# VectorE's order in one slot: the last tile's y is normalised by token ahead of m's low part

## The chip, the cores and the metric

The kernel runs on one core of a Trainium2 chip. The metric is device time in microseconds of that core, for one execution. The kernel before takes 620.37 us, the median of 3 runs (620.33 to 620.63).

## The reference

The input x has 8 batches of 1024 tokens with 256 channels (D), so 8192 tokens. A small product of silu(c) with wmod gives six rows for each batch: shift, scale and gain for an attention part (sa, ca, ga) and for a feed-forward part (sb, cb, gb). The gains are kept at least 0.25 away from zero. Then:

```
h = layernorm(x) * (1 + ca) + sa
q, v = h @ Wq.T, h @ Wv.T                  # 16 heads of 16 channels
state[t] = lam * state[t-1] + v[t]         # one decay for each head, along the tokens of a batch
y = layernorm(q * state) * gamma + beta
x = x + ga * ((y * silu(h @ Wg.T)) @ Wo.T)
m = layernorm(x) * (1 + cb) + sb
drive = square(relu(m @ W_fc.T)) @ W_proj.T     # 256 -> 1024 -> 256
x = x + gb * spikes(drive) / 5                  # spikes: a count from 0 to 5, five thresholds on drive
```

Products are computed to nearly fp32: each operand is split in a high part (rounded to fp32r) and a low part (the rest), and three products are summed (high with high, high with low, low with high).

## The kernel before

**Tiles and slots.** The 8192 tokens are 16 tiles (NT) of 512 tokens (T); a batch is two tiles. The work is software-pipelined over slots s = 0 to 16, after a prologue. In slot s a tile is handled in each stage: tile s+4 has its statistics of x taken, tile s+3 is normalised and modulated to h (stage X), tile s+2 goes through the value, query and gate products, the scan and the second layer norm, that of y (stage A), tile s+1 through the output product, the residual and the third layer norm, that of m (stage B), tile s through the feed-forward products, and tile s-1 is turned to spikes and stored (stage E). In slot 13 these are tile 15, the last one, for y, tile 14 for m, tile 13 for the feed-forward products and tile 12 for the spikes; stage X is empty, and so is the reload of Wo, which only even slots have.

**Order.** Every engine has its own function `slot(s, p)` that writes its instructions in a fixed order; the engines meet in semaphores alone. An instruction that waits holds up all that is behind it on its engine.

**Two ways through a layer norm.** y and m are computed with channels on the partitions, but their statistics need tokens there. Most tiles go to tokens and back by DMA through memory. A few, listed in `BACK` (L238), go back by TensorE instead: VectorE normalises by token into `by_token` (`normalise_by_token`, L905, its four instructions at L914), TensorE turns the eight blocks back to channels in PSUM (`turn_back`, L1215, transposes recorded as matmuls at L1229), and ScalarE reads them there (`affine_y`, L706). For y these are tiles 0 and 1, which are normalised in the prologue by calls outside of the slots, and tile 15. So inside the slots the branch of `goes_back("y", s)` is taken in slot 13 only. For m they are tiles 0 and 15; the m of tile 14, in slot 13, goes by DMA (`m_to_memory`, `m_to_channels`, L359 and L367).

**The orders in slot 13 that matter here.**
- VectorE (L1049): spikes of tile 12, mixed with the scan and q*state of tile 15 and the residual and m statistics of tile 14; statistics and moments of y of tile 15 (L1099 to L1101); low part of hidden chunk 7 (`chunk_low`, L1112; chunk 6 ahead of it); `m_low` of tile 14 (L1119), which waits for ScalarE's `m_high`; then `normalise_by_token("y")` of tile 15 (L1125). The next slot begins with `gated` (L1056, its instruction at L986), the spikes of tile 13 (L935, L938) and `z_low`.
- GpSimd (L540): low parts of hidden chunks 3 to 5, `inverse_std("y")` (L486, instructions at L488 and L491), which signals `rstd_ready`, and `add_count` (L512, its instruction at L516), a 128x1024 addition of tile 12.
- TensorE (L1338): gate product of tile 15, hidden chunks 6 and 7, y turned to tokens (`y_to_tokens`), the first half of tile 13's projection, 48 matmuls (`project(s, 0)`, L1258, recorded at L1250), `turn_back("y")` of tile 15, which waits for `by_token_normed`, and the second half, again 48 matmuls (`project(s, 1)`). Slot 14 begins with hidden chunks 0 to 2 of tile 14 (recorded at L1203), which need m_hi and m_lo.
- ScalarE (L742): hidden chunks, `modulate_m` (L694) when the DMA has brought m of tile 14, `m_high` (L701), then `affine_y` of tile 15.

Of the kernel before, what the change touches and what calls it, by code (L numbers as in the profile page):

```python
# [73 lines left out]
def adaln_block(nc, x_tok, x_ch, w_qvg_t, w_o_t, w_fc_t, w_proj_t, vectors, c_t, w_mod, out_tok):  # L74
# [15 lines left out]
    with ExitStack() as ctx:  # L90
        def sb(name, shape, dt=F32):
            return ctx.enter_context(nc.sbuf_tensor(name, shape, dt))
# [31 lines left out]
        y = sb("y", [P, H, T])  # L124
# [90 lines left out]
        S, X, A, B, E = 4, 3, 2, 1, -1  # L215

        def live(s, stage):

            return not isinstance(s, int) or 0 <= s + stage < NT
# [26 lines left out]
        def goes_back(k, s):  # L246

            return isinstance(s, int) and (k, s + TILE[k]) in BACK

        def starts(s):  # L250

            return isinstance(s, int) and s == 0
# [17 lines left out]
        def y_tokens(s):  # L270

            return pair[1] if isinstance(s, int) and s == -2 else drive if before(s) else pair[0]
# [37 lines left out]
        def over_blocks(row, blocks=C):  # L310
            return row[:, :].unsqueeze(1).to_broadcast([P, blocks, D])
# [513 lines left out]
        def _(dve):  # L825
# [46 lines left out]
            def stats_settled(k, s):  # L872
                wait(dve, stats_ready[k], s + (S if k == "x" else TILE[k]) + 1)

            def moments_of(k):

                for c in range(C):
                    last = nc.vector.bn_aggr(moments[k][:, :, c], stats[k][:, c, :])
                last.then_inc(moments_ready[k], 1)
# [25 lines left out]
            def normalise_by_token(k, s, p):  # L905

                t = s + TILE[k]
                order, _ = BACK[k, t]
                dve.wait_ge(rstd_ready[k], t + 1)
                if order > 2:  # L910
                    dve.wait_ge(turned_back, order - 2)
                for c in range(C):
                    source = xt[:, t % 2, c, :] if k == "x" else y_tokens(s)[:, c * D:(c + 1) * D]
                    last = nc.vector.tensor_scalar(by_token[:, order % 2, c, :], source, moments[k][:, 0, c:c + 1],  # L914
                                                   moments[k][:, 1, c:c + 1], ALU.subtract, ALU.mult)
                last.then_inc(by_token_normed, 1)
# [13 lines left out]
            def spike_pass(s, k):  # L930
                t = s + E
                if k == 0:
                    wait(dve, result_ready, t)
                    wait(dve, proj_done, t + 1)
                    last = nc.vector.tensor_scalar(count, drive[:, :], THETA[k], None, ALU.is_gt)  # L935
                else:
                    wait(dve, spike_step, STEPS * t + k)
                    last = nc.vector.scalar_tensor_tensor(count if k < STEPS - 1 else drive[:, :], drive[:, :],  # L938
                                                          THETA[k], count, ALU.is_gt, ALU.add)
                last.then_inc(spike_step, 1)  # L940
# [42 lines left out]
            def gated(s):  # L983
                t = s + B
                wait(dve, affine_ready, H * (t + 1))
                nc.vector.tensor_tensor(y[:, :, :], y[:, :, :], gate[:, :, :], ALU.mult).then_inc(z_ready, 1)  # L986

            def z_low(s):
                wait(dve, z_hi_ready, s + B + 1)
                nc.vector.tensor_tensor(z_lo[:, :, :], y[:, :, :], z_hi[:, :, :].bitcast(F32),  # L990
                                        ALU.subtract).then_inc(z_lo_ready, 1)
# [6 lines left out]
            def wo_times_gain(b):  # L998
                dve.wait_ge(wo_in, 16 * b + 16)
                dve.wait_ge(ga_in, 16 * b + 16)  # L1000
                nc.vector.tensor_tensor(raw_wo, raw_wo, over_blocks(ga_row, H), ALU.mult).then_inc(wo_scaled, 1)
# [28 lines left out]
            def last_spikes(s, p):  # L1030

                t, r = s + E, (p + E) % RING
                for c in range(C):
                    mine = y[:, :, :].rearrange("p h t -> p (h t)")[:, c * D:(c + 1) * D]
                    sums = last_block(c)[:, 0:D]
                    dve.wait_ge(block_done, c + 1)
                    for k, theta in enumerate(THETA):
                        if k == 0:
                            last = nc.vector.tensor_scalar(mine, sums, theta, None, ALU.is_gt)
                        else:  # L1040
                            dve.wait_ge(spike_step, STEPS * (t + c) + k)
                            last = nc.vector.scalar_tensor_tensor(mine, sums, theta, mine, ALU.is_gt, ALU.add)
                        last.then_inc(spike_step, 1)
                dve.wait_ge(spike_step, STEPS * (t + C))
                nc.vector.tensor_tensor(mine, mine, gb_row[:, :], ALU.mult).then_inc(last_scaled, 1)
                dve.wait_ge(last_scaled, 1)
                nc.vector.tensor_tensor(x1[:, r, C - 1, :], x1[:, r, C - 1, :], mine, ALU.add).then_inc(last_ready, 1)

            def slot(s, p):  # L1049
                if isinstance(s, int) and s == NT:  # L1050
                    last_spikes(s, p)
                    return

                last_z = live(s, B) and not live(s, A)
                if last_z:
                    gated(s)  # L1056
                if live(s, E):
                    spike_pass(s, 0)
                if last_z:
                    z_low(s)  # L1060
                if live(s, B) and not last_z:
                    gated(s)
                if live(s, E):
                    spike_pass(s, 1)
                if starts(s):
                    stats_of("x", s - 1, 1)
                if live(s, A) and not starts(s):
                    scan(s, p, [0])
                if live(s, B) and not last_z:
                    z_low(s)  # L1070
                if live(s, A) and not starts(s):
                    scan(s, p, [1])
                if starts(s):
                    stats_settled("x", s - 1)
                    moments_of("x")
                if live(s, A):
                    wait(dve, z_lo_ready, s + B + 1)
                    q_times_state(s, p)
                if starts(s):
                    ffn_gain_rows()  # L1080
                if live(s, E):
                    spike_pass(s, 2)
                    spike_pass(s, 3)
                if live(s, B):
                    attn_residual(s, p)
                    stats_of("m", s, p)
                    stats_settled("m", s)
                    moments_of("m")
                if live(s, E):
                    spike_pass(s, 4)  # L1090
                if live(s, B):
                    normalise_m(s, p)
                if live(s, E):
                    scale_count(s)
                if ends(s):
                    last_hidden(s)
                    chunk_low(s, F - 1)
                if live(s, A):
                    stats_of("y", s, p)  # L1099
                    stats_settled("y", s)  # L1100
                    moments_of("y")  # L1101
                if live(s, S):
                    stats_of("x", s, p)
                    stats_settled("x", s)
                    moments_of("x")
                if live(s, 0) and not ends(s):
                    chunk_low(s, F - 2)
                if live(s, X):
                    centre("x", s, p, 0)
                    centre("x", s, p, 1)  # L1110
                if live(s, 0) and not ends(s):
                    chunk_low(s, F - 1)  # L1112
                if live(s, X):
                    scale("x", s, 0)
                    scale("x", s, 1)
                if s % 2 == 0 and live(s, A):
                    wo_times_gain(s // 2 + 1)
                if live(s, B):
                    m_low(s, p)  # L1119
                if live(s, X):  # L1120
                    h_low(s)
                if s % 2 == 0 and live(s, A):
                    wo_low(s // 2 + 1)
                if live(s, A) and goes_back("y", s):
                    normalise_by_token("y", s, p)  # L1125
                if live(s, A) and not goes_back("y", s):
                    normalise("y", s, p)

# [331 lines left out]
```

## Time and profile before

| what | value |
|---|---|
| median of 3 runs | 620.37 us (620.33 to 620.63) |
| the profiled execution's own time | 619.36 us |
| its span, first to last instruction | 617.1 us |
| mean granted TensorE clock | 0.986 |
| TensorE busy | 581.6 us, 94% |
| VectorE busy | 496.2 us, 80% |
| ScalarE busy | 411.4 us, 67% |
| GpSimd busy | 309.0 us, 50% |

The profile is that of one execution. The span is what its trace covers; the execution's own time is 2.3 us longer. Times in rows are microseconds from the start of the span. The engines are PE (TensorE's matmuls), PEld (its weight loads), DVE (VectorE), ACT (ScalarE), POOL (GpSimd) and SP (SyncE). L914 is line 914 of the kernel before. In a timeline, matmuls overlap, so that the pace of TensorE is read from one start to the next, not from the length of one.

### The profile page before, as it was taken

The page shows a single profiled execution, that of the slowest core. Times are in us where ns is not written, and L with a number is a line of the kernel's source. Part 1 is how long each engine was busy: PE and PEld are TensorE (multiplying, and loading weights), DVE is VectorE, ACT ScalarE, POOL GpSimd, SP SyncE. Part 2 cuts the span into 40 slices and gives each one's busy share as a digit, 9 for nine tenths or more (in the row PEclk, how much of TensorE's full clock was granted, in tenths as well). Part 3 has the DMA queues.
Part 4 walks back from the last instruction along what each step waited for, and adds up shares of the span by engine and source line. Part 5 has one row for each costly group of instructions (what it writes and reads, how often), then busy time and mean ns, then how long its engine had stood idle before and what let it go on. Part 6 is the DMA issues. An engine that isn't in the chain of part 4 may idle for free.

```text
span 617.1 us, 9209 instructions
## 1 busy us (share of the span) xinstructions
PE 581.6 (94%) x3409; PEld 504.3 (82%) x3409; DVE 496.2 (80%) x869; ACT 411.4 (67%) x585; POOL 309.0 (50%) x262
## 2 busy tenths in 40 slices
PE   8987989999999999999999998999999999969996
PEld 7765878888888798888888887898978888868876
DVE  5688589799896979879797978979698997846567
ACT  4444948767785877678586867868577677645560
POOL 2664824737263474726356471636547262432445
PEclk8999999999999999999999999999999999979998
DMA  8412554646645464464645475363645463020102
GB/s 346 169 75 103 144 110 160 165 141 171 183 126 145 158 176 151 125 206 125 155 162 140 170 142 201 110 189 119 165 172 132 141 163 112 27 76 2 44 1 69
DMA packets 104653, 84.37 MB, mean 137 GB/s; under 512 B 66192, under 2 KB 91808, under 8 KB 104352
## 3 DMA queue, kind: packets, MB, share of 16 engines
q1 hardware_dynamic: 104320, 82.98, 46.0%
q8 instruction: 27, 0.44, 0.3%
q10 hardware_dynamic: 288, 0.79, 0.3%
q14 instruction: 18, 0.15, 0.1%
HBM read 46.94 MB, written 22.67 MB: 113 GB/s over the span
## 4 chain that ended last, share of the span: by engine, by line
DVE 40%; DMA 20%; ACT 14%; PE 12%; POOL 6%; issue 6%; SPq 1%; DVEq 0%; POOLq 0%; ACTq 0%
DMA m<-m_planes 9%; DMA m_planes<-by_token 8%; DVE spikes L938 5%; DVE state L946 5%; DVE z_lo L990 4%; ACT m L697 3%; DVE m_tok L925 3%; ACT h L716 3%; PE fc_ps L1203 3%; PE pair L1250 3%; DVE stats_m L869 3%; DVE spikes L935 3%; DVE h_lo L995 3%; DVE y L889 3%; ACT h_hi L726 2%
## 5 line engine op out<-in xcount | busy, mean ns | idle before, releaser
L497 POOL TENSOR_TENSOR sq_lo<-hidden_f,sq_hi 128x512 fp32r<-128x512 f32 x97 | 130.8, 1363 | 187.4 <-ACT sq_hi L667 185.5
L1250 PE MATMUL drive<-proj_hi,sq_hi 128*128 128x256 f32 x480 | 137.7, 287 | 9.9 <-DVE sq_lo L1019 9.8
L1250 PE MATMUL drive<-proj_lo,sq_hi 128*128 128x256 f32 x480 | 135.4, 282 | 0.0
L1250 PE MATMUL drive<-proj_hi,sq_lo 128*128 128x256 f32 x480 | 135.3, 282 | 0.0
L1203 PE MATMUL fc_ps<-m_hi,fc_hi 128*128 128x512 f32 x256 | 101.9, 398 | 0.9 <-ACT hidden_f L653 0.5
L1250 PEld LDWEIGHTS drive<-proj_hi,sq_hi 128*128 128x128 f32 x480 | 91.1, 190 | 13.9 <-DVE sq_lo L1019 12.7
L1203 PE MATMUL fc_ps<-m_hi,fc_lo 128*128 128x512 f32 x256 | 101.1, 395 | 0.0
L1250 PEld LDWEIGHTS drive<-proj_lo,sq_hi 128*128 128x128 f32 x480 | 91.2, 190 | 0.6
L1250 PEld LDWEIGHTS drive<-proj_hi,sq_lo 128*128 128x128 f32 x480 | 91.1, 190 | 0.0
L653 ACT ACTIVATE hidden_f<-fc_ps 128x512 f32<-128x512 f32 x128 | 74.7, 584 | 22.7 <-PE fc_ps L1203 22.6
L667 ACT ACTIVATE sq_hi<-hidden_f 128x512 fp32r<-128x512 f32 x128 | 80.7, 630 | 4.0 <-DVE hidden_f L1014 0.5
L1203 PE MATMUL fc_ps<-m_lo,fc_hi 128*128 128x512 f32 x256 | 80.4, 395 | 0.7 <-DVE m_lo L980 0.7
L660 ACT ACTIVATE hidden_f<-hidden_f 128x512 f32<-128x512 f32 x123 | 77.8, 633 | 3.9
L1203 PE MATMUL pair<-h_hi,qvg_hi 128*128 128x512 f32 x176 | 69.9, 397 | 0.0
L1203 PE MATMUL pair<-h_hi,qvg_lo 128*128 128x512 f32 x176 | 69.5, 395 | 0.0
L1203 PEld LDWEIGHTS fc_ps<-m_hi,fc_hi 128*128 128x128 f32 x256 | 48.2, 188 | 13.3 <-ACT hidden_f L653 2.3
L1203 PEld LDWEIGHTS fc_ps<-m_lo,fc_hi 128*128 128x128 f32 x256 | 47.9, 187 | 12.8 <-DVE m_lo L980 1.2
L980 DVE TENSOR_TENSOR m_lo<-m,m_hi 128x1024 fp32r<-128x1024 f32 x16 | 20.3, 1267 | 47.1 <-ACT m_hi L704 47.1
L1203 PEld LDWEIGHTS fc_ps<-m_hi,fc_lo 128*128 128x128 f32 x256 | 48.2, 188 | 9.9
L1203 PE MATMUL pair<-h_lo,qvg_hi 128*128 128x512 f32 x176 | 55.5, 396 | 0.7 <-POOL h_lo L615 0.7
L938 DVE SCALAR_TENSOR_TENSOR spikes<-drive,spikes 128x1024 f32<-128x1024 f32 x45 | 54.8, 1218 | 0.6
L697 ACT ACTIVATE m<-m,mod 128x512 f32<-128x512 f32 x28 | 21.3, 809 | 48.7 <-DMA m<-m_planes 48.7
(146 smaller groups left out, 1183.7 us busy)
## 6 DMA issues: line engine op xcount, KB each, us to landing
xt<-x_tok SPq DMA_DIRECT2D x16, 512.0 KB, 5.4
xr<-x_tok SPq DMA_DIRECT2D x16, 512.0 KB, 7.1
out_tok<-x SPq DMA_DIRECT2D x15, 512.0 KB, 4.8
h<-x_ch SPq DMA_DIRECT2D x14, 512.0 KB, 6.2
rows_x<-stat_rows_x SPq DMA_DIRECT2D x14, 512.0 KB, 4.4
m_planes<-by_token SPq DMA_DIRECT2D x14, 512.0 KB, 3.2
y_planes<-by_token SPq DMA_DIRECT2D x13, 512.0 KB, 2.8
rows_y<-stat_rows_y SPq DMA_DIRECT2D x13, 512.0 KB, 4.3
```

The costliest lines, as they stand in the source:

```text
L497: nc.gpsimd.tensor_tensor(sq_lo[:, k, :], sq[:, k % SQ, :], sq_hi[:, k, :].bitcast(F32), ALU.subtract).then_inc(sq_lo_ready, 1)
L653: nc.scalar.activation(relu[:, k % RELU, :], half(fc_ps, k % 2), ACT.Relu).then_inc(relu_ready, 1)
L660: nc.scalar.activation(sq[:, k % SQ, :], relu[:, k % RELU, :], ACT.Square).then_inc(sq_ready, 1)
L667: nc.scalar.activation(sq_hi[:, k, :], sq[:, k % SQ, :], ACT.Copy).then_inc(sq_hi_ready, 1)
L697: nc.scalar.activation(m[:, k, :], source, ACT.Identity, scale=at(SCALE_B, k, s, p, B), bias=at(SHIFT_B, k, s, p, B))\
L716: nc.scalar.activation(h[:, k, :], source, ACT.Identity, scale=at(SCALE_A, k, s, p, X), bias=at(SHIFT_A, k, s, p, X))\
L938: last = nc.vector.scalar_tensor_tensor(count if k < STEPS - 1 else drive[:, :], drive[:, :], THETA[k], count, ALU.is_gt, ALU.add)
L946: nc.vector.tensor_tensor_scan(state[:, a, k, :], lam[:, k:k + 1].to_broadcast([P, T]), half(VV, k), state[:, 1 - a, k, T - 1:T] if a else ...
L980: nc.vector.tensor_tensor(m_lo[:, r, :, :], m[:, :, :], m_hi[:, r, :, :].bitcast(F32), ALU.subtract).then_inc(m_lo_ready, 1)
L990: nc.vector.tensor_tensor(z_lo[:, :, :], y[:, :, :], z_hi[:, :, :].bitcast(F32), ALU.subtract).then_inc(z_lo_ready, 1)
L1203: last = nc.tensor.matmul(out, w[:, columns:columns + P], x, start=i == 0, stop=i == n - 1)
L1250: last = nc.tensor.matmul(out[:, c * D:(c + 1) * D], x[:, c * P:(c + 1) * P], w, start=start and i == 0, stop=stop and i == len(weights) - 1)
```

## The change

In VectorE's function of a slot, the call `normalise_by_token("y", s, p)` under `goes_back("y", s)` is moved from behind the low parts of m, h and Wo to a place ahead of them. Since the branch is taken in slot 13 alone, and neither an h nor a Wo is live there, four instructions (L914) change places with one (L980). No instruction, wait or DMA is added or removed, and no other engine's order is touched.

```diff
@@ -1115,14 +1115,14 @@
                     scale("x", s, 1)
                 if s % 2 == 0 and live(s, A):
                     wo_times_gain(s // 2 + 1)
+                if live(s, A) and goes_back("y", s):
+                    normalise_by_token("y", s, p)
                 if live(s, B):
                     m_low(s, p)
                 if live(s, X):
                     h_low(s)
                 if s % 2 == 0 and live(s, A):
                     wo_low(s // 2 + 1)
-                if live(s, A) and goes_back("y", s):
-                    normalise_by_token("y", s, p)
                 if live(s, A) and not goes_back("y", s):
                     normalise("y", s, p)
```

## Rows read from the trace of the kernel before

**Rows 1.** The page, part 1: busy time, share of the span, instructions.

```profile
PE 581.6 (94%) x3409; PEld 504.3 (82%) x3409; DVE 496.2 (80%) x869; ACT 411.4 (67%) x585; POOL 309.0 (50%) x262
```

**Rows 2.** The chain of waits, around 545: start us, us, what.

```profile
540.99 4.20 DMA m<-m_planes
...
547.85 0.04 DVE m_lo L980
...
549.00 1.91 DVE by_token L914 x4
...
550.95 1.97 PE pair L1229 x8
```

**Rows 3.** Timeline of PE: start us, us, instruction, [idle before <-releaser].

```profile
539.07 0.36 PE L1250 MATMUL drive<-proj_hi,sq_hi 128*128 128x256 f32 x1
...
544.71 0.28 PE L1250 MATMUL drive<-proj_hi,sq_lo 128*128 128x256 f32 x1
550.95 1.97 PE L1229 MATMUL pair<-ident,by_token 128*128 128x128 f32 x8 [5.96 <-DVE by_token L914]
552.57 0.56 PE L1250 MATMUL drive<-proj_hi,sq_hi 128*128 128x256 f32 x1
...
559.69 0.40 PE L1203 MATMUL fc_ps<-m_hi,fc_hi 128*128 128x512 f32 x1
```

**Rows 4.** Windows: us, PE, PEld, DVE, ACT, POOL busy, PEclk, DMA share, GB/s.

```profile
546.00:548.00 2.00, 0.00 (x0) 0.00 (x0) 0.15 (x1) 1.79 (x3) 0.00 (x0) 1.00 0.70 244
548.00:550.00 2.00, 0.00 (x0) 0.00 (x0) 2.00 (x4) 0.00 (x0) 0.00 (x0) 0.70 0.06 18
```

**Rows 5.** Timeline of DVE, slots 13 and 14.

```profile
542.39 0.69 DVE L1019 TENSOR_TENSOR sq_lo<-hidden_f,sq_hi 128x512 fp32r<-128x512 f32 x1 [0.26 <-ACT sq_hi L667]
547.85 1.23 DVE L980 TENSOR_TENSOR m_lo<-m,m_hi 128x1024 fp32r<-128x1024 f32 x1 [4.77 <-ACT m_hi L704]
549.00 1.89 DVE L914 TENSOR_SCALAR by_token<-pair,moments_y 128x256 f32<-128x256 f32 x4
554.43 1.22 DVE L986 TENSOR_TENSOR y<-y,gate 128x1024 f32<-128x1024 f32 x1 [3.55 <-ACT y L709]
559.96 1.23 DVE L935 TENSOR_SCALAR spikes<-drive 128x1024 f32<-128x1024 f32 x1 [4.30 <-PE drive L1250]
```

**Rows 6.** Timeline of POOL, slot 13: inverse_std of y, then add_count.

```profile
542.27 1.01 POOL L491 TENSOR_TENSOR moments_y<-var_eps_y,minus_half 128x4 f32<-128x4 f32 x1
543.24 2.39 POOL L516 TENSOR_TENSOR x<-x,spikes 128x1024 f32<-128x1024 f32 x1
```

**Rows 7.** Timeline of PE, prologue: y of tile 1 turned back, and what follows.

```profile
54.63 1.09 PE L1229 MATMUL drive<-ident,by_token 128*128 128x128 f32 x8
55.49 0.50 PE L1203 MATMUL fc_ps<-m_hi,fc_hi 128*128 128x512 f32 x1
```

**Rows 8.** Timeline of ACT: m_hi of tile 14, affine_y of tile 15, hidden chunk 0.

```profile
546.76 1.06 ACT L704 ACTIVATE m_hi<-m 128x1024 fp32r<-128x1024 f32 x1
552.95 1.45 ACT L709 ACTIVATE y<-pair,per_channel 128x512 f32<-128x512 f32 x2 [5.13 <-PE pair L1229]
...
561.29 0.60 ACT L653 ACTIVATE hidden_f<-fc_ps 128x512 f32<-128x512 f32 x1 [4.54 <-PE fc_ps L1203]
```

**Rows 9.** Timeline of DVE, prologue: y of tile 1 normalised by token, then m_low.

```profile
52.70 1.88 DVE L914 TENSOR_SCALAR by_token<-drive,moments_y 128x256 f32<-128x256 f32 x4
55.47 1.90 DVE L980 TENSOR_TENSOR m_lo<-m,m_hi 128x1024 fp32r<-128x1024 f32 x1 [0.90 <-ACT m_hi L704]
```

**Rows 10.** Timeline of POOL in the same stretch of the prologue.

```profile
51.70 4.58 POOL L573 TENSOR_TENSOR proj_lo<-x,proj_hi 128x2048 fp32r<-128x2048 f32 x1
```

**Rows 11.** Timeline of POOL, slot 14: add_count.

```profile
577.53 2.38 POOL L516 TENSOR_TENSOR x<-x,spikes 128x1024 f32<-128x1024 f32 x1
```

**Rows 12.** Timeline of DVE, slot 14: low part of hidden chunk 7.

```profile
577.54 2.92 DVE L1019 TENSOR_TENSOR sq_lo<-hidden_f,sq_hi 128x512 fp32r<-128x512 f32 x1 [1.13 <-ACT sq_hi L667]
```

**Rows 13.** Timeline of PE, slot 14: the projection of chunk 7.

```profile
580.51 0.39 PE L1250 MATMUL drive<-proj_hi,sq_hi 128*128 128x256 f32 x1 [0.91 <-DVE sq_lo L1019]
```

## The prediction

> **What bounds the kernel now.** I read the page first, then the chain of waits around slot 13, then the timelines of the four engines there. The page makes TensorE the busiest engine by far, 94% of the span [rows 1], so time is won where TensorE stands still or runs slowly. The timeline of PE has its longest stop late in the kernel just where the change acts: 5.96 us of idle before the turning of y of tile 15, released by DVE L914, the normalisation by token [rows 3]. The chain of waits says why that instruction came so late. It does not run through y but through m of tile 14: the DMA that brings m (540.99 to 545.19), ScalarE's m_hi, VectorE's m_low, and only then L914, because it stands behind m_low in VectorE's order [rows 2]. VectorE itself had nothing to do: after the low part of hidden chunk 7 (542.39 + 0.69 = 543.08) it sat idle for 4.77 us until m_hi came [rows 5]. The data of y had been there for most of that: GpSimd's inverse deviation, the last thing L914 needs, ended at 542.27 + 1.01 = 543.28 [rows 6].
>
> The stop has a second price. In the windows the granted clock is 1.00 until 548 and has a mean of 0.70 from 548 to 550 [rows 4], so it fell from the higher level (2.4 GHz) to the lower (1.2 GHz) after TensorE had stood still from 545 on. What follows runs slowly at first: the eight transposes take 552.57 - 550.95 = 1.62 us from start to next start, and the 48 matmuls of the projection's second half 559.69 - 552.57 = 7.12 us, against 544.71 - 539.07 = 5.64 us for 47 steps of the first half, 5.76 us with one more step of 0.12 [rows 3].
>
> **The change, part by part.** The four instructions of L914 move ahead of m_low. They issue no DMA and pass no queue but VectorE's own.
>
> 1. *When they start.* VectorE is free at 543.08, the releaser comes at 543.28. The other wait, for an older turning back, is one of the prologue. From a release to the start it was 0.03 us for m_low (m_hi ended at 546.76 + 1.06 = 547.82 [rows 8], m_low started at 547.85 [rows 5]); rounded up to 0.04, they start at 543.32. In the trace they take 1.89 us [rows 5], so they end at 545.21. They fit in the 4.77 us of idle, and cost nothing on VectorE.
>
> 2. *When TensorE goes on.* From the end of L914 (550.89) to the first transpose (550.95) it was 0.06 us, so 545.27 now. TensorE finishes the first half at 544.71 + 0.28 = 544.99, so its stop shrinks from 5.96 to about 0.3 us. The start of the transposes moves by 550.95 - 545.27 = 5.68 us.
>
> 3. *The clock.* It was still at 1.00 for the first 3 us of the long stop [rows 4], so I take it as 1.00 through a stop of 0.3 us. At that level the turning of tile 1's y took 55.49 - 54.63 = 0.86 us to the next start [rows 7], 0.76 less than 1.62. The second half then costs what the first costs, 5.76 us, 1.36 less than 7.12.
>
> 4. *The sum.* 5.68 + 0.76 + 1.36 = 7.80 us. Hidden chunk 0 of slot 14, at 559.69 before, starts at 545.27 + 0.86 + 5.76 = 551.89.
>
> **What is late next.** Three things must be there for slot 14 to move as a whole.
> m: m_low still starts at 547.85, since L914 is over by 545.21, and ends at 549.07 [rows 5]. Chunk 0 needs it at 551.89: 2.8 us to spare. This is the cover of the moved order; without it m_low would be late by 1.9 us at most and still be in time.
> y: ScalarE can take y only when m_hi is done, at 546.76 + 1.06 = 547.82; two instructions of together 1.45 us [rows 8] end at 549.30. The gating (1.22 us [rows 5]) ends at 550.55, z_hi (a copy of the same shape as m_hi, 1.06 us) at 551.65. VectorE's first spikes need the end of the projection, which came 0.27 us after the start of chunk 0, so 552.16 instead of 559.96; ScalarE's first hidden chunk moves from 561.29 to 553.49. Both engines are free by 1.6 us or more before, as they were before the change by more.
> GpSimd: add_count runs from 543.24 to 545.63 [rows 6]; the spikes need its result at 552.16.
> So TensorE alone sets the start of slot 14, and what is behind it has no DMA in its chain that starts from another clock: the whole rest moves by 7.80 us. I take the full value, since each bound here has more than a microsecond to spare.
>
> **Into the measure.** The span goes from 617.1 to 609.3 us, and the execution's own time from 619.36 to 611.56 us. The median of the runs, 620.37, is 1.01 us above that execution, and with the same distance the forecast is 620.37 - 7.80 = 612.57, rounded to 612.6 us. The smaller unknowns are the start of L914 (from 543.3 to half a microsecond later, should GpSimd's operation show its end early) and where the clock stands (both terms of step 3, within some 0.2 us): the forecast's own range is 612.1 to 613.2.
>
> **Beside GpSimd.** L914 would now run next to add_count, which starts 0.08 us ahead of it. In this trace there are operations of VectorE that lengthen next to GpSimd: m_low of the prologue takes 1.90 instead of 1.23 us [rows 9, 5] with GpSimd's L573 running from 51.70 to 56.28 [rows 10]. But in that same stretch L914, of the same size and also from PSUM, starts a microsecond after L573 and takes 1.88 us [rows 9, 10]: not lengthened. I take 1.89.
> The Trainium skill (SBUF — State Buffer, Who interferes with whom) counts tensor_scalar, which L914 is, among the operations that can take the port pair shared with GpSimd, with the one that comes second blocked until the first is done; by this the sum would be 5.5 us instead of 7.8. That the trace speaks against it holds for sources in PSUM, which the row has.
>
> **The rivals.**
> *a. L914 is held by add_count.* It would then start at 545.63 + 0.03 and end at 547.55, TensorE would go on at 547.60, 2.33 us later than in the sum. The stop would be 2.6 us, short enough for the clock by step 3. Gain 5.47 us: 614.9. For it: the lengthened m_low. Against it: L914 in rows 9. 5%.
> *b. The clock falls all the same.* The low stretch of before ran from about 549.3 to about 555.5, some 6.3 us. If one like it fell on work without a stop, it would cost half of that, 3.1 us: 615.7. Against it: the clock held for the first 3 us of the stop [rows 4]. 4%.
> *c. A tie in slot 14 turns.* The low part of chunk 7 took 2.92 us there, and not the 0.69 of rows 5, since GpSimd's add_count had started 0.01 us ahead of it and ended at 579.91 [rows 11, 12]; TensorE waited 0.91 us for it [rows 13]. A shift that is not quite the same on both engines could let VectorE go first; then the 0.91 us come on top: 611.7. For it: the margin of 0.01 us. Against it: both reach this point from the same matmuls. 9%.
> The Trainium skill (SBUF — State Buffer, Summary: rules for kernel authors) has whichever of the two issues second block fully until the first is done when VectorE has two inputs in SBUF; the row agrees, 577.54 + 2.92 being 0.55 us behind the end of add_count.
> *d. Nothing changes.* TensorE's stop would have a second cause that ends at the same time as L914, hidden behind it. The order of TensorE has only `by_token_normed` there, and slot 14 has its three margins. 2%, 620.4.
> *e. Slower: GpSimd's inverse deviation is late.* The moved instructions now make m_low wait for GpSimd, whose operation stands behind three low parts of hidden chunks. It decides from the point where L914 ends later than 550.89, so where the deviation ends after 548.96, 5.7 us later than it does. Each lengthening of the size seen in rows 12 is 2.92 - 0.69 = 2.23 us; three of them make 6.7 us, 1.0 us past that point: 621.4. Against it: 543.28 in rows 6, with such work already around it. 2%.
>
> **How the numbers follow.** The forecast has 78%, c 9%, a 5%, b 4%, d 2%, e 2%. The range from 611.4 to 614.0 holds the forecast and c, with some room on the upper side for a part of a; a, b, d and e, 13%, are left out. A measurement of this kernel can tell 0.2%, about 1.2 us, from no change. Forecast, a, b and c are all faster by more than that: 96%. Within it is d, 2%, slower is e, 2%.
>
> **What would show it.** In the profile of the changed kernel: L914 at about 543.3, taking 1.9 us, and m_low at about 547.85 as before with an idle of some 2.6 us ahead of it (step 1); the stop of PE before L1229 at about 0.3 us (step 2); PEclk at 1.00 through 540 to 560, with matmuls of the second half 0.12 us apart from the first on (step 3); slot 14's first L1203 at about 551.9, and every later instruction some 7.8 us earlier, with a span of 609.3 (step 4). L914 lengthened or starting at 545.6 would mean a; a PEclk under 0.9 anywhere after 540, b; a low part of chunk 7 of 0.7 us, c. The forecast is wrong if slot 14's first chunk waits for m_lo, or if the part from there to the end is not as long as before (617.1 - 559.69 = 57.4 us).

## The result and the profile after

The kernel after takes 610.59 us (median of 4 runs, 610.05 to 611.31) against 620.46 us of the kernel before beside it (4 runs, 620.33 to 620.63): a ratio of 0.984, 95% interval 0.982 to 0.986. It is faster, as forecast, but by 9.9 us and not by 7.8, and the time lies below the range that ended at 611.4. Its profiled execution took 611.07 us with a span of 608.8 us, where 609.3 was forecast.

In slot 13 the profile shows what the sum said. VectorE's timeline (start us, us, instruction, idle before and its releaser), answering to [rows 5]:

```profile
541.87 0.69 DVE L1019 TENSOR_TENSOR sq_lo<-hidden_f,sq_hi 128x512 fp32r<-128x512 f32 x1 [0.24 <-ACT sq_hi L667]
542.81 1.90 DVE L914 TENSOR_SCALAR by_token<-pair,moments_y 128x256 f32<-128x256 f32 x4 [0.24 <-POOL moments_y L491]
547.33 1.23 DVE L980 TENSOR_TENSOR m_lo<-m,m_hi 128x1024 fp32r<-128x1024 f32 x1 [2.62 <-ACT m_hi L704]
548.66 1.23 DVE L986 TENSOR_TENSOR y<-y,gate 128x1024 f32<-128x1024 f32 x1
551.64 1.22 DVE L935 TENSOR_SCALAR spikes<-drive 128x1024 f32<-128x1024 f32 x1 [1.75 <-PE drive L1250]
```

L914 (the normalisation of y) stands ahead of L980 (m_low), released by GpSimd's inverse deviation and no longer by m; the 4.77 us of idle ahead of m_low [rows 5] have become 0.24 us ahead of L914 and 2.62 us ahead of L980. TensorE's timeline, answering to [rows 3]:

```profile
544.21 0.28 PE L1250 MATMUL drive<-proj_hi,sq_lo 128*128 128x256 f32 x1
544.76 1.09 PE L1229 MATMUL pair<-ident,by_token 128*128 128x128 f32 x8 [0.28 <-DVE by_token L914]
545.61 0.37 PE L1250 MATMUL drive<-proj_hi,sq_hi 128*128 128x256 f32 x1
...
551.37 0.40 PE L1203 MATMUL fc_ps<-m_hi,fc_hi 128*128 128x512 f32 x1
```

The stop fell from 5.96 to 0.28 us; the transposes take 545.61 - 544.76 = 0.85 us (1.62 before), the second half 551.37 - 545.61 = 5.76 us (7.12 before). The windows (us, busy of PE, PEld, DVE, ACT, POOL, granted clock, DMA share, GB/s) have the clock at 1.00 in both, where [rows 4] had 0.70 in the second:

```profile
546.00:548.00 2.00, 2.00 (x19) 2.00 (x19) 0.67 (x1) 1.97 (x4) 0.00 (x0) 1.00 0.77 262
548.00:550.00 2.00, 2.00 (x19) 2.00 (x19) 1.78 (x2) 0.71 (x2) 0.00 (x0) 1.00 0.00 0
```

GpSimd's add_count ran beside L914, from 542.74 to 545.12, and L914 took its usual 1.90 us. GpSimd's timeline:

```profile
542.74 2.38 POOL L516 TENSOR_TENSOR x<-x,spikes 128x1024 f32<-128x1024 f32 x1
```

The chain of waits now runs through GpSimd's deviation of y instead of the DMA of m [rows 2]; ahead of it stand GpSimd's low parts of chunks 3 to 5:

```profile
537.32 3.77 POOL sq_lo L497 x3
...
541.76 1.02 POOL moments_y L491
...
542.81 1.91 DVE by_token L914 x4
...
544.76 1.09 PE pair L1229 x8
545.85 5.68 PE drive L1250 x48
```

To set aside what happens before slot 13 and after, I use VectorE's residual addition (L966), once in each slot. From VectorE's timelines, first the kernel before, then the kernel after:

```profile
530.48 1.21 DVE L966 TENSOR_TENSOR x<-pair,xr 128x1024 f32<-128x1024 f32 x1
...
567.03 1.23 DVE L966 TENSOR_TENSOR x<-pair,xr 128x1024 f32<-128x1024 f32 x1 [1.06 <-PE pair L1250]
```

```profile
529.97 1.21 DVE L966 TENSOR_TENSOR x<-pair,xr 128x1024 f32<-128x1024 f32 x1
...
558.71 1.22 DVE L966 TENSOR_TENSOR x<-pair,xr 128x1024 f32<-128x1024 f32 x1 [1.06 <-PE pair L1250]
```

From slot 13's to slot 14's it was 36.55 us and is 28.74 us, 7.81 less. From there to the end of the span it was 50.1 us and is 50.1 us. Up to slot 13 the kernel after was 0.51 us ahead, with no instruction in another place: that is one execution against another. So the pair of profiles has the 7.80 us of the sum (28.74 against 36.55), and what needed explaining was the other 2 us between the medians. Two theories stood at this point. Theory 1: these 2 us are the spread between executions, from stops and the clock in places that the change does not touch. Theory 2: the change gives more than my sum in undisturbed executions.

### The profile page after: what moved, and what is told of

It is laid out like the page before. It is cut to its first block, busy times and chain, and to the rows that moved or that the text cites. A ratio compares the mean times of both kernels' runs of the same rounds, so it can differ in the third digit from the quotient of the medians.

```text
span 608.8 us, 9209 instructions
## 1 busy us (share of the span) xinstructions
PE 579.9 (95%) x3409; PEld 502.3 (82%) x3409; DVE 496.4 (82%) x869; ACT 411.4 (68%) x585; POOL 308.5 (51%) x262
## 4 chain that ended last, share of the span: by engine, by line
DVE 40%; DMA 18%; PE 14%; ACT 14%; POOL 7%; issue 6%; DVEq 0%; SPq 0%; POOLq 0%; ACTq 0%
DMA m<-m_planes 9%; DMA m_planes<-by_token 7%; DVE spikes L938 5%; DVE state L946 5%; PE fc_ps L1203 4%; DVE z_lo L990 4%; PE drive L1250 3%; ACT m L697 3%; ACT h L716 3%; DVE m_tok L925 3%; DVE stats_m L869 3%; PE pair L1250 3%; DVE h_lo L995 3%; ACT h_hi L726 2%; DVE spikes L935 2%
## 5 line engine op out<-in xcount | busy, mean ns | idle before, releaser
L980 DVE TENSOR_TENSOR m_lo<-m,m_hi 128x1024 fp32r<-128x1024 f32 x16 | 21.0, 1310 | 43.0 <-ACT m_hi L704 43.0
```

Of the source, the lines that this page charges most:

```text
L980: nc.vector.tensor_tensor(m_lo[:, r, :, :], m[:, :, :], m_hi[:, r, :, :].bitcast(F32), ALU.subtract).then_inc(m_lo_ready, 1)
```

## The experiments

The runs fall in three groups (sessions, in the words of the expectations), each on a chip of its own, with runs of the kernel before beside them: the first four kernels, the second four, the last three. "L966 to L966" stands for the time from VectorE's residual addition of slot 13 to that of slot 14.

**The kernel before, once more.** No edit.

> The kernel before, unchanged, to get the span and the mean granted clock of each of its timed runs beside those of the kernel after. Theory 1 (clock): the gain beyond the 7.8 us that the sum gave is time at the lower clock which the profiled execution of before had less of than its timed runs. Then the timed runs show a mean clock below the 0.986 of the first profile, near 0.983 to 0.984 (1 us more of work at half the clock is 2 us more of low stretch, 2/617 * 0.5 = 0.002), and time falls with the clock from run to run. Theory 2 (something outside the clock, such as transfers or a chip that differs): the mean clock of the timed runs is 0.986 and the time 620.4 all the same.

Measured: 621.76 us (12 runs, 618.8 to 625.16); the 29 runs of the same kernel beside them have a median of 622.11 us and reach from 618.70 to 624.05. The mean clocks of the 12 go from 0.980 to 0.996, and a run with a higher one is shorter (correlation -0.82; only -0.46 in the 29 runs beside them). Their mean is 0.986, where theory 1 had 0.983 to 0.984, and the median time is 1.3 us above the 620.4 that theory 2 had: neither expectation held as it stood. The three runs known before the prediction had lain within 0.3 us; the kernel's own spread is over twenty times that. Its profile has the stop of slot 13 with a smaller price. TensorE's timeline and the windows:

```profile
551.79 1.97 PE L1229 MATMUL pair<-ident,by_token 128*128 128x128 f32 x8 [5.85 <-DVE by_token L914]
```

```profile
548.00:552.00 4.00, 0.21 (x1) 0.21 (x2) 3.04 (x5) 0.66 (x1) 0.00 (x0) 0.89 0.26 89
552.00:556.00 4.00, 4.00 (x25) 4.00 (x25) 0.71 (x1) 1.45 (x2) 0.00 (x0) 0.68 0.00 0
```

The same windows of the first profile:

```profile
548.00:552.00 4.00, 1.05 (x5) 1.06 (x6) 2.89 (x5) 0.00 (x0) 0.00 (x0) 0.60 0.03 9
552.00:556.00 4.00, 4.00 (x22) 4.00 (x21) 1.22 (x1) 1.76 (x3) 0.00 (x0) 0.55 0.00 0
```

The stop is nearly the same, 5.85 us, but the clock fell later and was back sooner. With the lower level counted as 0.50, the means of the windows put the fall at about 551.1 and the return at 554.6, against 548.8 and 555.6 in the first profile. From L966 to L966 it is 35.61 us, 0.94 less than in the first profile.

**The kernel after, once more.** No edit.

> The kernel after, unchanged. Theory 1 (clock): runs fall in groups that differ by about 1 us with the mean clock (0.998 and 0.995 near 610.1; 0.993 to 0.994 near 611.2), and the part from slot 14's first hidden chunk to the end is 57.4 us in every profile. Theory 2: runs at the same clock still spread by 1 us, or the part from slot 14 on has another length than 57.4 us.

Measured: 613.60 us (6 runs, 612.59 to 614.62), ratio to the kernel before in this group 0.987 (0.985 to 0.989). The runs form two groups 1.9 us apart, but the clock does not sort them (0.989 to 0.996 in the quicker one, 0.981 to 0.991 in the other), a part of theory 1 that missed. From L966 to L966 it is 28.71 us and from there to the end 50.1, as in the first profile; the profiled execution is 3.4 us longer all the same (614.45 against 611.07), and 2.7 us of it are there by slot 1's L966 (106.05 against 103.33). Where they arise shows in slot 0. VectorE's timeline, of the first profile of after and of this one:

```profile
76.38 1.40 DVE L869 BATCH_NORM_STATS2 stats_y<-by_token 128x6 f32<-128x256 f32 x4 [3.96 <-DMA by_token<-y_planes]
```

```profile
78.61 1.41 DVE L869 BATCH_NORM_STATS2 stats_y<-by_token 128x6 f32<-128x256 f32 x4 [6.06 <-DMA by_token<-y_planes]
```

and TensorE's timeline of the same two:

```profile
80.54 0.39 PE L1250 MATMUL drive<-proj_hi,sq_hi 128*128 128x256 f32 x1 [1.72 <-DVE sq_lo L1019]
```

```profile
82.77 0.58 PE L1250 MATMUL drive<-proj_hi,sq_hi 128*128 128x256 f32 x1 [3.84 <-DVE sq_lo L1019]
```

The DMA that brings y of tile 2 landed 2.2 us later (0.8 us of it because it was issued later). VectorE waits for it with the low part of chunk 6 behind that wait, and TensorE needs this low part: it stands still for 3.84 instead of 1.72 us, and the clock falls for longer. Windows of this profile:

```profile
80.00:84.00 4.00, 1.23 (x5) 1.23 (x6) 3.93 (x17) 0.09 (x1) 2.91 (x4) 0.80 0.74 150
84.00:88.00 4.00, 3.85 (x18) 3.55 (x18) 3.55 (x5) 3.94 (x6) 0.18 (x1) 0.50 0.37 39
```

It is the pattern of slot 13 in another place: a wait that holds up something ready behind it.

**The clock kept through the stop.** The kernel before, with TensorE:

```diff
                 if live(s, A) and goes_back("y", s):
+                    pe.wait_ge(relu_ready, (s + 1) * F)
+                    for _ in range(24):
+                        nc.tensor.matmul(half(fc_ps, 1), idle_hi[:, 0:P], idle_hi, start=True, stop=True)
                     turn_back("y", s + A)
```

> The kernel before with 24 extra 128x512 matmuls on TensorE ahead of the turning back of the last tile's y. They fill the stop of 5.96 us (24 * 0.235 = 5.6 us), so VectorE's order and the stop stay and only the clock is kept; nothing reads their sums. If the sum's two terms of the clock (0.76 + 1.36 = 2.12 us) were of the right size also in timed runs: 620.4 - 2.1 = 618.3. Theory 1 (the timed runs of before lose more to the clock than the profiled one did): 617.0 to 617.6, and the mean clock above 0.99. Rival (the fall of the clock is not due to the stop): 620.4.

Measured: 619.49 us (12 runs) against 622.11, ratio 0.996 (0.994 to 0.998), so 1.2 to 3.5 us won with y as late as ever. The absolute times of the expectation missed, as the whole group lay 1.7 us higher. The profile is sharper. TensorE's timeline and a window:

```profile
546.96 5.65 PE L1378 MATMUL fc_ps<-sq_hi 128*128 128x512 f32 x24
553.25 1.09 PE L1229 MATMUL pair<-ident,by_token 128*128 128x128 f32 x8 [0.64 <-DVE by_token L914]
```

```profile
552.00:556.00 4.00, 3.36 (x27) 2.94 (x26) 1.33 (x4) 1.45 (x2) 0.00 (x0) 1.00 0.00 0
```

The 24 added matmuls fill the stop and the clock stays at 1.00. The transposes take 1.09 us in all and not 1.97, and from L966 to L966 it is 34.59 us: 1.96 less than the first profile of before (2.12 in the sum), 1.02 less than the second. The terms of the clock are real and were of the right size for the profile that they were read from; they have no one size.

**The new order, but late.** The kernel after, with VectorE:

```diff
                 if live(s, A) and goes_back("y", s):
+                    dve.wait_ge(m_hi_ready, s + B + 1)
                     normalise_by_token("y", s, p)
```

> The kernel after with one more wait: the moved normalisation waits for m_hi of tile 14, so the order is the new one but it starts as late as m_low did (547.85). My theory (what counts is that y no longer waits for m): L914 ends at 549.74, TensorE's stop is 4.8 us, the clock falls all the same, and the gain is only the 1.22 - 0.06 us of m_low that no longer stands ahead: 619.2. Rival (the order as such, or m_low out of the way, brings the gain): near 612.

Measured: 621.09 us (12 runs), ratio 0.999 (0.997 to 1.001): no change that this can tell, and the 1.2 us that were expected lie within the interval. VectorE's and TensorE's timelines:

```profile
551.28 1.90 DVE L914 TENSOR_SCALAR by_token<-pair,moments_y 128x256 f32<-128x256 f32 x4 [4.79 <-ACT m_hi L704]
553.10 1.21 DVE L980 TENSOR_TENSOR m_lo<-m,m_hi 128x1024 fp32r<-128x1024 f32 x1
```

```profile
553.23 1.95 PE L1230 MATMUL pair<-ident,by_token 128*128 128x128 f32 x8 [4.84 <-DVE by_token L914]
```

The stop is 4.84 us, 1.1 less, as expected, and m_low, now second, holds up nobody. The rival, that the order as such brings the gain, would have had a time near 612 and falls. L966 to L966 is 34.88 us, 1.67 less than the first profile of before and 0.73 less than the second: a gain of this size drowns in the spread of the runs.

**The tie of rival c undone.** The kernel after, with GpSimd:

```diff
+                if s == NT - 2:
+                    pool.wait_ge(late_lo_ready, 2 * s + 2)
                 if live(s, E) and s < NT:
                     add_count(s, p)
```

> The kernel after, with one wait on GpSimd: in slot 14 its add_count waits for the low part of hidden chunk 7 (late_lo_ready). It measures the tie of my rival c by itself. My theory: chunk 7's low part takes 0.69 instead of 2.92 us, TensorE's wait of 0.91 us ahead of the projection of chunk 7 goes, and all that follows comes 0.91 us earlier; the part from VectorE's residual addition of slot 14 (L966) to the end gets 0.9 us shorter than the 50.1 us of the kernel after. Rival: TensorE is held right behind by something else, and nothing is won.

Measured: 610.99 us (6 runs, 609.94 to 612.99), in a group in which the kernel before has 619.79 and the kernel after 613.08. The 2.1 us between the last and this are more than the profile gives for the edit. VectorE's and GpSimd's timelines:

```profile
569.37 0.69 DVE L1021 TENSOR_TENSOR sq_lo<-hidden_f,sq_hi 128x512 fp32r<-128x512 f32 x1 [1.12 <-ACT sq_hi L669]
```

```profile
570.14 2.39 POOL L516 TENSOR_TENSOR x<-x,spikes 128x1024 f32<-128x1024 f32 x1 [0.73 <-DVE sq_lo L1021]
```

Chunk 7's low part takes 0.69 us against 2.92 in [rows 12]; from slot 14's L966 to the end it is 48.9 us, 1.2 less and not 0.9 as expected. The idle of 0.91 us in [rows 13] undercounts the loss, as it starts only at the end of the matmul before. Counted from start to start, in the kernel after, it was 2.00 us from the last matmul ahead of the wait (571.01) to the transposes behind chunk 7's six matmuls (573.01), where seven steps of 0.12 us would be 0.84: 1.16 us lost.

**The low parts of chunks 6 and 7 first, in slot 0 only.** The same edit of VectorE in the kernel before and in the kernel after:

```diff
+                if starts(s):
+                    chunk_low(s, F - 2)
                 if live(s, A):
                     stats_of("y", s, p)
                     stats_settled("y", s)
                     moments_of("y")
+                if starts(s):
+                    chunk_low(s, F - 1)
                 if live(s, S):
                     stats_of("x", s, p)
...
-                if live(s, 0) and not ends(s):
+                if live(s, 0) and not ends(s) and not starts(s):
                     chunk_low(s, F - 2)
...
-                if live(s, 0) and not ends(s):
+                if live(s, 0) and not ends(s) and not starts(s):
                     chunk_low(s, F - 1)
```

> The kernel before with another order of VectorE in slot 0 alone: the low part of hidden chunk 6 stands ahead of the statistics of y, that of chunk 7 between those of y and of x. In slot 0 TensorE stood still for 1.7 to 3.8 us for chunk 6, as VectorE waited for the DMA that brings y of tile 2, and where it was 3.8 us the clock fell for 6.8 us. Theory 1 (the spread between executions and the 2 us beyond my sum come mostly from this stop and the clock behind it): the stop goes, no fall of the clock near 80 us, and the runs lie closer together, at 619 to 621. Rival (the spread comes from elsewhere): the runs still reach from 618.7 to 624.

> The same new order in slot 0 with the change under study. Theory 1: faster than e6_before_lows_first by 7.8 us, or by 1 us less where the clock behind the long stop of slot 13 stays low for one stretch of 3.4 us and not two (6.9), and about 1 us faster than the kernel after. Theory 2 (the change gives 9.9 us for a reason that I don't know): faster than e6_before_lows_first by 9.5 us or more.

Measured: 619.13 us (12 runs, 617.5 to 622.0; ratio 0.9995, 0.998 to 1.001, so no change that this can tell) and 611.23 us (6 runs, 610.45 to 612.31), 1.9 us below the kernel after in this group, where 1 us was expected. The change under study is worth 7.9 us between the two medians, where 7.8, or 6.9 by the clock, was expected and theory 2 wanted 9.5 or more. In the profile of the first the stop of slot 0 has shrunk to 0.7 us. The spread narrows only in part: before, 4.5 us against 5.1 of the plain kernel in this group; after, 1.9 us against 4.1. In the kernel before it hardly does, so slot 0 is at most one source of the spread and not the only one; how large a one these runs do not show. L966 to L966 is 28.74 us in the second profile.

**The kernel after, a third time.** No edit.

> The kernel after, unchanged, beside the three above and more runs of the kernel before. Theory 1: from VectorE's residual addition of slot 13 to that of slot 14 (L966) it is 28.7 to 28.8 us as in both profiles so far, whatever the whole time; the whole time between 610 and 615, and the gain over the medians of many runs 7 to 8.5 us. Theory 2: the gain is again near 9.9 us.

Measured: 613.08 us (6 runs, 610.47 to 614.60), ratio 0.989 (0.986 to 0.992), 6.7 us between the medians, a little under the 7 to 8.5 us that theory 1 had. L966 to L966: 28.72 us.

**Both side findings together.** The edits of slot 0 and of add_count, on the kernel after.

> The kernel after with both side findings: the low parts of hidden chunks 6 and 7 early in slot 0 (VectorE) and add_count of slot 14 behind the low part of chunk 7 (GpSimd). My theory: the part from slot 14's L966 to the end is 48.9 us instead of 50.1, no stop of TensorE in slot 0, so 1.2 us from the tie and 0.5 to 1.5 us from slot 0: a median 1.5 to 2.5 us below that of the kernel after in the same session. Rival: the order in slot 0 gives nothing (y's statistics come later by what TensorE wins), and only 1.2 us are won.

Measured: 609.96 us (6 runs, 608.64 to 612.47), 2.4 us below the kernel after in the same group and with a ratio of 0.984 (0.982 to 0.987) to the kernel before; 1.5 to 2.5 us were expected. From slot 14's L966 to the end 48.9 us. It is the quickest kernel of this study; with six runs and this spread, the 1.2 us of the tie are shown by the profile and the share of slot 0 is not settled.

**Before and after, a last time.** No edits.

> The kernel before, unchanged. From slot 13's L966 to slot 14's it took 36.55, 35.61 and 36.35 us in three profiles, by where the low stretch of the clock fell on TensorE's work. Theory 1: 34.4 (no fall) to about 38 us (a low stretch of 6.8 us wholly on work, which costs half of it, on top of 34.4), and the gain of the change in a session, as medians, between 6.5 and 8.5 us. Theory 2: the gain is 9.9 us again.

> The kernel after, unchanged. Theory 1: 28.7 us between the two L966, whatever the chip and the clock elsewhere; its median 6.5 to 8.5 us below that of the kernel before. Theory 2: 9.9 us below.

Measured: 619.54 us (12 runs), with 620.25 for the 17 runs of the same kernel beside them, and 612.34 us (6 runs, 611.14 to 614.82); ratio of the second to the kernel before 0.989 (0.986 to 0.991), 7.8 us between the medians of the group, within the 6.5 to 8.5 us of theory 1. L966 to L966: 36.24 us, within its 34.4 to 38, and 28.74 us.

## Why the prediction was right in its mechanism and wrong in its number

Times in us. "To the turn" is from slot 13's L966 to the start of the transposes of y, "from the turn" from there to slot 14's L966.

| profile | to the turn | from the turn | sum |
|---|---|---|---|
| before, first | 20.47 | 16.08 | 36.55 |
| before, second | 20.38 | 15.23 | 35.61 |
| before, lows first | 20.45 | 15.90 | 36.35 |
| before, fourth | 20.47 | 15.77 | 36.24 |
| before, clock kept | 20.64 | 13.95 | 34.59 |
| after, new order but late | 19.34 | 15.54 | 34.88 |
| after, first | 14.79 | 13.95 | 28.74 |
| after, second | 14.77 | 13.94 | 28.71 |
| after, third and fourth | 14.78 | 13.94, 13.96 | 28.72, 28.74 |
| after, the three edited ones (no tie, lows first, both) | 14.76 to 14.80 | 13.94, 13.95 | 28.71 to 28.74 |

*Steps 1 and 2* (when L914 starts, when TensorE goes on) held. L914 started 0.04 us behind the end of the deviation and took 1.90 us beside add_count (542.74 to 545.12), so rival a did not come, nor the 5.5 us that the prediction worked out for a blocked L914. The start of the transposes moved by 5.68 us, the number forecast.

*Step 3* (the clock) held for the profile that it was worked out from: 16.08 - 13.95 = 2.13 us against 2.12. One reading in it was off: a mean of 0.70 over 548 to 550 [rows 4] puts the fall of the clock at 548.8 and not at the 549.3 of rival b, whose price would be 3.4 us and not 3.1. The four profiles of a kernel with the whole stop give 1.28 to 2.13 us for it, by when the clock fell and rose. The local gain is therefore 6.9 to 7.8 us, 7.5 as a mean of the four. I had taken the top of it as a fixed size; this error points away from the result, which was larger than the forecast and not smaller.

*What is late next* held: m_low had 2.62 us of idle ahead of it, VectorE's first spikes 1.75 us, and from slot 14's first chunk, at 551.37 where 551.9 was forecast, to the end it was 57.4 us as before. The tie of rival c stayed, with the low part behind add_count by 0.02 us and again of 2.92 us. GpSimd's and VectorE's timelines of the kernel after:

```profile
569.21 2.38 POOL L516 TENSOR_TENSOR x<-x,spikes 128x1024 f32<-128x1024 f32 x1
```

```profile
569.23 2.92 DVE L1019 TENSOR_TENSOR sq_lo<-hidden_f,sq_hi 128x512 fp32r<-128x512 f32 x1 [1.13 <-ACT sq_hi L667]
```


*The step that failed is "Into the measure".* I set the forecast as the median of three runs minus the sum, and its width as the errors of the sum (612.1 to 613.2) with a rival at either side. That takes the kernel's own level as known to a few tenths, since the three runs shown lay within 0.3 us. Over all groups the kernel before has 91 runs from 617.3 to 625.2, with a median of 620.48, and the kernel after 22 runs from 610.05 to 614.82, with a median of 612.72. These medians differ by 7.8 us; the means, 620.70 and 612.61, by 8.1 (7.4 to 8.8, 95%, by resampling the runs; this takes them as independent of their group, which they may not be). The medians of the four groups of runs differ by 9.9, 8.5, 6.7 and 7.8 us. The first is the comparison that the forecast was held against: its four runs of after are all among the lowest six of the 22, while its four of before lie at the middle of the 91. So the miss came from the level of the kernel after in that group. That the forecast of 612.6 us meets the median of the 22 within 0.1 us is in part luck, since the mean local gain is 7.5 us and the groups differ by more.

Theory 2 finds no support. No later group and no profile shows 9.5 us, and outside of the two marks the kernel after has nothing shorter: its first mark comes at 530.0 to 533.5 us in four profiles of the unchanged kernel, that of before (lows first included) at 529.6 to 531.4, and from the second mark to the end both take 50.1 to 50.2 us. The profile had a warning that I passed over: its own execution was 1.0 us below the median of the runs, more than three times what the runs differed by, and I carried this over as a constant distance.

What stays open is why the four runs of after in that first group lie so low. Four picked at random from the 22 would all be among the lowest six in 15 of 7315 cases, so chance within one common spread is a poor account. Something that differs between the groups, their chips among it, may set a level: the medians of the kernel after go from 610.6 to 613.6 us by group. The mean clocks of those four runs, 0.993 to 0.998, are on the high side of the 22 (0.981 to 1.000, correlation with time -0.65). This fits theory 1 but names no cause, and no run here tells a chip's level from chance. Open too are why the four runs of before lie so close together, and what makes the part of the spread that slot 0 does not. How often each stop falls on which side of the clock I can't tell from one profile for each kernel.

## What to carry to other kernels

A long idle on the busiest engine is worth its length plus what the clock loses on the work behind it, and a wait that stands ahead of ready work in a fixed order (m_low ahead of y here, y's statistics ahead of a low part in slot 0) is the first thing to look for behind it. Work a local gain out between two marks close around the change, and ask separately how far whole executions differ; three runs that agree do not tell that, and a profiled execution that stands outside them is the sign. A range for a whole time has to hold that spread, even where the sum is right to a hundredth.

## What the runs showed of the hardware that was not expected

The price in lost clock of the same stop of TensorE (5.85 to 5.96 us) went from 1.28 to 2.13 us between executions with the same instructions in that slot. A landing 2.2 us later of one DMA, with nothing changed in the program, had become 2.7 us by the residual addition of the next slot, with a longer fall of the clock between. A VectorE subtraction with both inputs in SBUF took 2.92 us and not 0.69 when GpSimd's addition had started 0.01 us ahead of it, while a normalisation from PSUM beside an addition of the same size took its usual 1.90 us. The Trainium skill (SBUF — State Buffer, Who interferes with whom) says that a VectorE instruction with two SBUF inputs contends with a GpSimd instruction that reads SBUF, and that one with at most one SBUF input, outside the two-port modes, does not. These runs agree with both: the subtraction was held, with an end 0.55 us behind that of the addition [rows 11, 12], and the normalisation, which reads from PSUM, was not. The prediction's sentence on the port pair, with its 5.5 us, did not take the second of these into account.
